# Four engine orders of an eight-core convolution and state-space kernel, laid anew

### What does this kernel compute?

```python
x = x + _L0_conv_ref(_gn(x), ...)   # mask about each channel's centre of mass, relu, 3x3 convolution
x = x + _L1_conv_ref(_gn(x), ...)   # FIR up by 2, bias, leaky relu, clip, FIR down by 2
x = x + _L2_conv_ref(_gn(x), ...)   # 1x1 and 2x2 convolutions to three resolutions, and at each
                                    # two selective scans, forward and backward:
                                    #   h = h * exp(delta * A) + delta * B * x;  y = sum(h * C)
                                    # then layer norms, silu gate, 1x1 convolution out
x = x + _L3_conv_ref(_gn(x), ...)   # as L1, with another bias
```

### Which lines change?

Only the four lists change. No operation, wait, buffer, tile or transfer is added or taken away; each operation stands once in the old list and once in the new. The diff, cut to three places of SyncE's list (the head, the stores of sample 0, the end) and two of VectorE's (the head, and the samples 1 to 3):

```diff
 SP_ORDER = """
-load.1@1 load.0@1 spill@0 load.0@2 load.1@2 sx.0.2@0 bcw.0@0 bl.0@0 sx.1.3@0 bcw.1@0 cl.0@0 bl.1@0 cl.1@0 bcw.2@0
-sx.2.2@0 sx.2.0@0 sx.2.3@0 sx.2.1@0 bl.2@0 bl.4@0 cl.2@0 bl.3@0 bl.5@0 cl.3@0 cl.5@0 cl.4@0 sx.3.1@0 sx.3.2@0 sx.3.0@0
...
-bcw.0@2 cl.9@1 cl.8@1 bcw.1@2 bcw.2@2 cl.0@2 sx.0.2@2 bl.1@2 bl.0@2 sx.1.3@2 cl.1@2 sx.2.2@2 sx.2.0@2 bl.3@2 store.0@0
-sx.2.1@2 sx.2.3@2 bl.2@2 bl.5@2 store.1@0 cl.3@2 bl.4@2 cl.2@2 cl.4@2 cl.5@2 back@1 bl.6@2 sx.3.1@2 sx.3.0@2 sx.3.2@2
...
+load.0@1 load.1@1 spill@0 load.1@2 sx.0.2@0 bcw.0@0 bl.0@0 sx.1.3@0 cl.0@0 bcw.1@0 bl.1@0 sx.2.2@0 cl.1@0 sx.2.3@0
+sx.2.1@0 bcw.2@0 sx.2.0@0 load.0@2 bl.3@0 bl.2@0 cl.2@0 bl.5@0 bl.4@0 cl.3@0 cl.5@0 cl.4@0 sx.3.2@0 sx.3.3@0 sx.3.0@0
...
+cl.8@1 cl.9@1 bcw.1@2 bcw.2@2 bl.0@2 bl.9@1 bl.1@2 sx.0.2@2 cl.0@2 sx.1.3@2 cl.1@2 sx.2.2@2 sx.2.0@2 store.0@0
+store.1@0 back@1 sx.2.1@2 sx.2.3@2 cl.2@2 bl.2@2 bl.3@2 bl.5@2 bl.4@2 cl.3@2 cl.5@2 cl.4@2 bl.6@2 sx.3.0@2 sx.3.1@2
...
 DVE_ORDER = """
-wv.1@0 ww.1@0 wu.0@0 ww.0@0 wu.1@0 wa.0@0 wb.0@0 wa.1@0 wa.2@0 wb.1@0 wb.2@0 kron.0@0 kron.1@0 wa.3@0 wb.3@0
...
-mr.1.1@1 ms.1@1 mc.1@1 mb.1@1 md.1@1 mx.1@1 kron.2@0 sp4.0@0 sp4.1@0 kron.3@0 db.0@0 sc.0.0@0 sc.1.0@0 hc.0@0 hc.1@0
...
+wv.1@0 ww.1@0 ww.0@0 wu.0@0 wu.1@0 wa.0@0 wa.1@0 wb.0@0 wb.1@0 wa.2@0 wb.2@0 kron.0@0 kron.1@0 kron.2@0 wa.3@0 wb.3@0
+cap.1.0.0@0 cap.1.0.1@0 cap.1.0.2@0 cap.1.0.3@0 cap.1.0.4@0 cap.1.0.5@0 cap.1.0.6@0 cap.1.0.7@0 cap.1.0.8@0 fold@0
+kron.3@0 fin.1.0.0@0 fin.1.0.1@0 cap.1.1.0@0 cap.1.1.1@0 cap.1.1.2@0 cap.1.1.3@0 cap.1.1.4@0 cap.1.1.5@0 mr.0.0@1
...
-sc.5.1@1 cap.1.0.2@2 db.4@1 hc.5@1 sc.6.0@1 cap.1.0.3@2 cap.1.0.4@2 cap.1.0.5@2 sp4.3@1 cap.1.0.6@2 db.5@1 cap.1.0.7@2
-sc.6.1@1 cap.1.0.8@2 mix.1.0@1 hc.6@1 mix.1.1@1 fin.1.0.0@2 cap.1.1.0@2 fin.1.0.1@2 cap.1.1.1@2 cap.1.1.2@2
...
+sc.4.1@2 sc.5.0@2 hc.4@2 sc.5.1@2 hc.5@2 db.4@2 sc.6.0@2 db.5@2 sp4.3@2 cap.1.0.0@3 cap.1.0.1@3 gate@1 cap.1.0.2@3
+sc.6.1@2 sc.7.0@2 sc.7.1@2 cap.1.0.3@3 mix.1.0@2 mix.1.1@2 hc.6@2 hc.7@2 cap.1.0.4@3 mix.1.2@2 cap.1.0.5@3 cap.1.0.6@3
...
```

More of the change, by code:

```diff
@@ L140 @@
[L140 to L164, removed]
@@ L190 @@
-turn.0.0.0@3 turn.0.0.1@3 turn.0.0.2@3 turn.0.0.3@3 down.0.1.8@2 gm1.1.1@3 up.0.0.0@3 up.0.0.1@3 up.0.0.2@3 up.0.0.3@3
-down.0.0.0@3 down.0.0.1@3 gm2.1.1@3 up.0.0.4@3 up.0.0.5@3 down.0.0.2@3 down.0.0.3@3 up.0.0.6@3 up.0.0.7@3 up.0.0.8@3
-down.0.0.4@3 down.0.0.5@3 turn.0.1.0@3 turn.0.1.1@3 down.0.0.6@3 turn.0.1.2@3 turn.0.1.3@3 down.0.0.7@3 down.0.0.8@3
-up.0.1.0@3 up.0.1.1@3 up.0.1.2@3 down.0.1.0@3 up.0.1.3@3 up.0.1.4@3 down.0.1.1@3 up.0.1.5@3 up.0.1.6@3 down.0.1.2@3
-up.0.1.7@3 down.0.1.3@3 down.0.1.4@3 down.0.1.5@3 up.0.1.8@3 down.0.1.6@3 down.0.1.7@3 down.0.1.8@3
+wc.3.3@0 turn.1.0.2@0 turn.1.0.3@0 wc.3.1@0 up.1.0.0@0 up.1.0.1@0 up.1.0.2@0 gm1.2.1@0 up.1.0.3@0 up.1.0.4@0
@@ new lines @@
+down.1.0.0@0 down.1.0.1@0 up.1.0.5@0 up.1.0.6@0 down.1.0.2@0 down.1.0.3@0 gm2.2.1@0 up.1.0.7@0 up.1.0.8@0 down.1.0.4@0
+down.1.0.5@0 turn.1.1.0@0 turn.1.1.1@0 down.1.0.6@0 turn.1.1.2@0 turn.1.1.3@0 down.1.0.7@0 gm1.0.0@1 down.1.0.8@0
+up.1.1.0@0 up.1.1.1@0 up.1.1.2@0 down.1.1.0@0 gm2.0.0@1 down.1.1.1@0 down.1.1.2@0 up.1.1.3@0 up.1.1.4@0 up.1.1.5@0
+up.1.1.6@0 up.1.1.7@0 up.1.1.8@0 down.1.1.3@0 down.1.1.4@0 down.1.1.5@0 down.1.1.6@0 gm2.0.1@1 down.1.1.7@0
+down.1.1.8@0 gm1.3.0@0 gm2.3.0@0 gm1.3.1@0 gm2.3.1@0 f1@0 f2@0 f3@0 v.0@0 conv.0.0@1 v.1@0 conv.0.1@1 bc.0@0
@@ new lines @@
+conv.0.2@1 bc.1@0 yi.0@0 yi.1@0 conv.0.3@1 v.2@0 conv.0.4@1 bc.2@0 red.0@0 red.1@0 conv.0.5@1 z@0 conv.1.0@1
+conv.1.1@1 conv.1.2@1 cen.0@0 conv.1.3@1 conv.1.4@1 conv.1.5@1 gm1.2.0@1 conv.2.0@1 var.0@0 gm2.2.0@1 red.2@0 red.3@0
+turn.1.0.0@1 turn.1.0.1@1 cen.1@0 turn.1.0.2@1 turn.1.0.3@1 conv.2.1@1 yi.2@0 up.1.0.0@1 up.1.0.1@1 up.1.0.2@1 var.1@0
+up.1.0.3@1 conv.3.0@1 v.3@0 conv.3.1@1 conv.3.2@1 conv.3.3@1 red.4@0 conv.2.2@1 conv.2.3@1 conv.3.4@1 conv.2.4@1
+conv.2.5@1 conv.3.5@1 red.5@0 up.1.0.4@1 down.1.0.0@1 gm1.2.1@1 gm1.0.0@2 gm2.0.0@2 down.1.0.1@1 down.1.0.2@1
@@ new lines @@
+gm2.2.1@1 gm1.0.1@2 down.1.0.3@1 down.1.0.4@1 up.1.0.5@1 up.1.0.6@1 up.1.0.7@1 turn.1.1.0@1 turn.1.1.1@1 turn.1.1.2@1
+up.1.0.8@1 down.1.0.5@1 down.1.0.6@1 down.1.0.7@1 down.1.0.8@1 turn.1.1.3@1 red.6@0 red.7@0 gm2.0.1@2 up.1.1.0@1
+up.1.1.1@1 up.1.1.2@1 up.1.1.3@1 up.1.1.4@1 down.1.1.0@1 cen.2@0 up.1.1.5@1 down.1.1.1@1 down.1.1.2@1 up.1.1.6@1
+up.1.1.7@1 up.1.1.8@1 down.1.1.3@1 down.1.1.4@1 down.1.1.5@1 gm1.3.0@1 down.1.1.6@1 down.1.1.7@1 down.1.1.8@1 var.2@0
+yi.3@0 conv.0.0@2 gm1.3.1@1 gm2.3.0@1 red.8@0 conv.0.1@2 gm2.3.1@1 conv.0.2@2 f1@1 f2@1 f3@1 red.9@0 bc.0@1 bc.1@1
@@ new lines @@
+conv.0.3@2 v.0@1 conv.0.4@2 conv.0.5@2 v.1@1 red.10@0 v.2@1 conv.1.0@2 conv.1.1@2 conv.1.2@2 red.11@0 conv.1.3@2
+cen.3@0 conv.1.4@2 var.3@0 yi.0@1 red.0@1 red.1@1 bc.2@1 yi.1@1 conv.1.5@2 cen.0@1 var.0@1 gm1.2.0@2 bo.0@0 conv.2.0@2
+bo.1@0 conv.2.1@2 z@1 conv.2.2@2 conv.2.3@2 gm2.2.0@2 red.2@1 conv.2.4@2 turn.1.0.0@2 turn.1.0.1@2 red.3@1
+turn.1.0.2@2 turn.1.0.3@2 conv.2.5@2 gm1.1.0@0 up.1.0.0@2 up.1.0.1@2 up.1.0.2@2 up.1.0.3@2 cen.1@1 conv.3.0@2
+conv.3.1@2 conv.3.2@2 var.1@1 yi.2@1 red.4@1 conv.3.3@2 gm1.1.1@0 conv.3.4@2 conv.3.5@2 v.3@1 down.1.0.0@2
@@ new lines @@
+down.1.0.1@2 gm1.2.1@2 red.5@1 up.1.0.4@2 gm2.2.1@2 down.1.0.2@2 up.1.0.5@2 up.1.0.6@2 down.1.0.3@2 down.1.0.4@2
+up.1.0.7@2 up.1.0.8@2 turn.1.1.0@2 turn.1.1.1@2 down.1.0.5@2 turn.1.1.2@2 turn.1.1.3@2 down.1.0.6@2 up.1.1.0@2
+up.1.1.1@2 down.1.0.7@2 down.1.0.8@2 up.1.1.2@2 up.1.1.3@2 up.1.1.4@2 up.1.1.5@2 down.1.1.0@2 down.1.1.1@2
+down.1.1.2@2 up.1.1.6@2 down.1.1.3@2 down.1.1.4@2 up.1.1.7@2 up.1.1.8@2 gm1.3.0@2 down.1.1.5@2 down.1.1.6@2
+down.1.1.7@2 gm2.3.0@2 down.1.1.8@2 red.6@1 red.7@1 gm1.3.1@2 cen.2@1 gm2.3.1@2 var.2@1 z@2 yi.3@1 f1@2 f2@2 gm2.1.0@0
@@ new lines @@
+gm1.0.0@3 gm1.0.1@3 f3@2 gm2.1.1@0 bc.0@2 red.8@1 gm2.0.0@3 bc.1@2 turn.0.0.0@0 turn.0.0.1@0 red.9@1 turn.0.0.2@0
+turn.0.0.3@0 bc.2@2 turn.0.1.0@0 turn.0.1.1@0 v.0@2 v.1@2 up.0.0.0@0 up.0.0.1@0 up.0.0.2@0 up.0.0.3@0 turn.0.1.2@0
+down.0.0.0@0 turn.0.1.3@0 gm2.0.1@3 down.0.0.1@0 up.0.0.4@0 up.0.0.5@0 down.0.0.2@0 down.0.0.3@0 up.0.0.6@0 up.0.0.7@0
+up.0.0.8@0 up.0.1.0@0 down.0.0.4@0 down.0.0.5@0 down.0.0.6@0 up.0.1.1@0 up.0.1.2@0 red.10@1 down.0.0.7@0 down.0.0.8@0
+red.11@1 up.0.1.3@0 up.0.1.4@0 yi.0@2 cen.3@1 up.0.1.5@0 down.0.1.0@0 down.0.1.1@0 down.0.1.2@0 v.2@2 down.0.1.3@0
@@ new lines @@
+up.0.1.6@0 up.0.1.7@0 var.3@1 up.0.1.8@0 down.0.1.4@0 down.0.1.5@0 down.0.1.6@0 down.0.1.7@0 down.0.1.8@0 red.0@2
+red.1@2 yi.1@2 conv.0.0@3 conv.0.1@3 conv.0.2@3 cen.0@2 conv.0.3@3 var.0@2 conv.0.4@3 conv.0.5@3 conv.1.0@3 red.2@2
+conv.1.1@3 conv.1.2@3 red.3@2 conv.1.3@3 conv.1.4@3 conv.1.5@3 conv.2.0@3 gm1.2.0@3 conv.2.1@3 gm2.2.0@3 conv.2.2@3
+yi.2@2 turn.1.0.0@3 turn.1.0.1@3 conv.2.3@3 cen.1@2 red.4@2 conv.2.4@3 conv.2.5@3 var.1@2 turn.1.0.2@3 turn.1.0.3@3
+red.5@2 up.1.0.0@3 up.1.0.1@3 v.3@2 up.1.0.2@3 up.1.0.3@3 conv.3.0@3 conv.3.1@3 bo.0@1 up.1.0.4@3 conv.3.2@3
@@ new lines @@
+conv.3.3@3 conv.3.4@3 conv.3.5@3 up.1.0.5@3 down.1.0.0@3 down.1.0.1@3 gm1.2.1@3 down.1.0.2@3 up.1.0.6@3 gm2.2.1@3
+red.6@2 red.7@2 up.1.0.7@3 up.1.0.8@3 down.1.0.3@3 down.1.0.4@3 down.1.0.5@3 down.1.0.6@3 turn.1.1.0@3 turn.1.1.1@3
+bo.1@1 turn.1.1.2@3 turn.1.1.3@3 down.1.0.7@3 down.1.0.8@3 yi.3@2 up.1.1.0@3 up.1.1.1@3 up.1.1.2@3 up.1.1.3@3
+up.1.1.4@3 up.1.1.5@3 down.1.1.0@3 down.1.1.1@3 down.1.1.2@3 up.1.1.6@3 up.1.1.7@3 up.1.1.8@3 down.1.1.3@3
+down.1.1.4@3 gm1.3.0@3 down.1.1.5@3 down.1.1.6@3 down.1.1.7@3 down.1.1.8@3 gm2.3.0@3 red.8@2 red.9@2 gm1.3.1@3 cen.2@2
@@ new lines @@
+var.2@2 gm2.3.1@3 gm1.1.0@1 f1@3 f2@3 f3@3 v.0@3 bc.0@3 gm1.1.1@1 bc.1@3 v.1@3 red.10@2 red.11@2 v.2@3 yi.0@3 cen.3@2
+red.0@3 red.1@3 bc.2@3 cen.0@3 yi.1@3 var.3@2 var.0@3 z@3 gm2.1.0@1 turn.0.0.0@1 turn.0.0.1@1 turn.0.0.2@1 gm2.1.1@1
+red.2@3 turn.0.0.3@1 red.3@3 up.0.0.0@1 up.0.0.1@1 up.0.0.2@1 up.0.0.3@1 cen.1@3 up.0.0.4@1 down.0.0.0@1 yi.2@3
+down.0.0.1@1 down.0.0.2@1 up.0.0.5@1 up.0.0.6@1 var.1@3 turn.0.1.0@1 turn.0.1.1@1 red.4@3 down.0.0.3@1 turn.0.1.2@1
+turn.0.1.3@1 v.3@3 red.5@3 up.0.0.7@1 down.0.0.4@1 up.0.0.8@1 down.0.0.5@1 down.0.0.6@1 down.0.0.7@1 down.0.0.8@1
@@ new lines @@
+up.0.1.0@1 up.0.1.1@1 up.0.1.2@1 up.0.1.3@1 up.0.1.4@1 down.0.1.0@1 down.0.1.1@1 down.0.1.2@1 down.0.1.3@1 up.0.1.5@1
+up.0.1.6@1 up.0.1.7@1 red.6@3 up.0.1.8@1 down.0.1.4@1 down.0.1.5@1 down.0.1.6@1 down.0.1.7@1 down.0.1.8@1 red.7@3
+cen.2@3 var.2@3 bo.0@2 yi.3@3 gm1.1.0@2 gm2.1.0@2 bo.1@2 turn.0.0.0@2 turn.0.0.1@2 turn.0.0.2@2 turn.0.0.3@2 gm1.1.1@2
+red.8@3 up.0.0.0@2 up.0.0.1@2 up.0.0.2@2 red.9@3 gm2.1.1@2 up.0.0.3@2 up.0.0.4@2 down.0.0.0@2 down.0.0.1@2
+turn.0.1.0@2 turn.0.1.1@2 down.0.0.2@2 turn.0.1.2@2 turn.0.1.3@2 down.0.0.3@2 down.0.0.4@2 up.0.0.5@2 up.0.0.6@2
@@ new lines @@
+up.0.0.7@2 up.0.0.8@2 red.10@3 up.0.1.0@2 up.0.1.1@2 down.0.0.5@2 down.0.0.6@2 up.0.1.2@2 up.0.1.3@2 down.0.0.7@2
+down.0.0.8@2 up.0.1.4@2 up.0.1.5@2 red.11@3 down.0.1.0@2 cen.3@3 down.0.1.1@2 down.0.1.2@2 var.3@3 up.0.1.6@2
```

(51 more changed lines are left out.)

156 lines of the change are left out of this document (44 added, 112 removed).

### Where does the old version spend its time?

How to read it: one execution, slowest core, us unless ns; L and a number is a source line. 1 busy time by engine, 2 the same in 40 slices (tenths; PEclk the granted TensorE clock), 3 DMA queues, 4 the chain that set the end, 5 groups by cost and what they waited for, 6 DMA issues and landing times.

```text
span 849.9 us, 11261 instructions; the slowest of 8 cores (838.1 to 849.9 us)
## 1 busy us (share of the span) xinstructions
PE 731.3 (86%) x4164; PEld 495.7 (58%) x4164; DVE 723.4 (85%) x670; ACT 544.1 (64%) x1095; POOL 1.8 (0%) x5
## 2 busy tenths in 40 slices
...
GB/s 222 133 1 1 77 71 202 62 72 152 81 95 72 122 178 58 47 180 153 48 41 57 128 101 141 135 89 92 0 112 131 129 58 144 141 76 1 20 20 39
...
## 3 DMA queue, kind: packets, MB, share of 16 engines
...
## 4 chain that ended last, share of the span: by engine, by line
PE 32%; DVE 28%; issue 18%; DMA 11%; ACT 10%; SPq 2%; DVEq 0%; ACTq 0%
DVE hb L1571 12%; PE ps L906 8%; PE ps L928 7%; DMA dx_t<-dx 6%; DVE hb L1587 5%; PE ps L871 4%; DVE hb L1553 4%; DMA b_t<-scr 3%; PE ps L842 2%; PE ps L884 2%; ACT da L1293 2%; DVE ys L1452 2%; PE ps L1025 2%; ACT da L1288 2%; PE ps L962 1%
## 5 line engine op out<-in xcount | busy, mean ns | idle before, releaser
L1571 DVE TENSOR_TENSOR_SCAN hb<-da,hb 128x1570 f32<-128x1570 f32 (+2 forms) x88 | 286.0, 3275 | 5.1 <-ACT da L1288 3.5
L928 PEld LDWEIGHTS ps<-down_k,ys 121*128 121x128 f32 x1152 | 141.8, 197 | 29.4 <-DVE ys L1452 11.5
L928 PE MATMUL ps<-down_k,ys 121*128 121x66 f32 (+2 forms) x1152 | 145.9, 280 | 15.0 <-DVE ys L1452 12.4
L906 PE MATMUL ps<-xt,up_k 123*121 123x256 f32 (+2 forms) x512 | 149.8, 434 | 10.3 <-ACT ys L1202 5.5
L842 PE MATMUL ps<-pad,conv_w 128*128 128x392 f32 x432 | 151.2, 497 | 1.1 <-ACT pad L1182 1.1
L1293 ACT ACTIVATE da<-dx_t,a_neg 128x784 f32<-128x784 f32 x128 | 114.0, 942 | 49.0 <-DVE hb L1571 30.2
L1587 DVE TENSOR_TENSOR hb<-hb,c_t 128x3136 f32<-128x3136 f32 (+1 forms) x48 | 143.5, 3008 | 0.2
L1202 ACT ACTIVATE ys<-ps 121x512 f32<-121x512 f32 x144 | 84.0, 593 | 79.9 <-PE ps L906 61.8
L1553 DVE TENSOR_TENSOR hb<-dx_t,b_t 128x3136 f32<-128x3136 f32 x32 | 109.0, 3418 | 13.2 <-PE ps L1025 5.0
L842 PEld LDWEIGHTS ps<-pad,conv_w 128*128 128x128 f32 x432 | 80.7, 190 | 61.3 <-issue 5.2
L906 PEld LDWEIGHTS ps<-xt,up_k 123*121 123x121 f32 x512 | 83.8, 192 | 54.1 <-ACT ys L1202 23.5
...
...
## 6 DMA issues: line engine op xcount, KB each, us to landing
...
```

Of the source, the lines that this page charges most:

```text
L906: mm = nc.tensor.matmul(out[0:KP, at:at + len(tiles) * P], up_k[1 - p][0:KP + 2, 4 * a + b, :], x16[0:KP + 2, pa[0]:pa[-1] + 1:2, pb[0]:pb ...
L928: mm = nc.tensor.matmul(img(ps[:, reg, 0:17 * WW])[:, h + h0:h + h1, w + w0:w + w1], ys[0:KP, y % NY, at + n * P:at + (n + 1) * P], down_k ...
L1571: nc.vector.tensor_tensor_scan(h, a, b, 0.0, ALU.mult, ALU.add).then_inc(scan_done, 1)
```

### How long did it take before?

| | |
|---|---|
| time, median of 3 | 849.33 us |
| profiled execution, time / span of its slowest core | 851.72 us / 849.9 us |
| spans of the 8 cores | 838.1 to 849.9 us |
| VectorE busy | 723.4 us (85%) |
| TensorE busy | 731.3 us (86%) |
| ScalarE busy | 544.1 us (64%) |
| mean granted TensorE clock, slowest core | 0.937 |
| scans (L1571) | 88, 286.0 us, 3275 ns each |
| `cap` (L1452) | 144, 56.9 us, 422 ns each |

### What was expected?

The prediction took VectorE to bound the long middle, with head and tail as chains. From 849.3 us it took 8 us for the middle and 1 us for head and tail: 840 us, range 830 to 852 us.

### Did it help?

Slower: a run takes 1.7% more time than it did.

The changed kernel takes 863.73 us against 849.04 us in the same comparison: ratio 1.0174, 95% interval 1.0154 to 1.0194. It is slower by 1.7%, some 15 us. The profiled execution took 863.72 us, its slowest core 861.9 us (core 3; before, core 0).

What follows compares the result with a forecast made beforehand.

Steps and rivals of the forecast that it cites:

- VectorE bounds the middle: Between 113 and 420 us VectorE is busy 292.39 of 307 us; the change removes none of its 723.4 us of work.
- the order can mend the single waits: Middle: single waits for ScalarE's scan input (4.6 us), TensorE's buffer (4.2 us) and late decays (1.7 us) are mendable order faults.
- a quarter of VectorE's 32 idle us in the middle comes back (8 us): Middle, up to 790 us: some 32 us idle over 677 us; filling holes opens smaller ones, so only 8 us gained.
- the moved loads and stores are not on the path in the middle: Middle: the transfers that the change moves were taken to be off the path; no us were given to them.
- head and tail gain about 1 us: First 113 us and the 60 us tail: both are chains that gain little, together 1 us.
- moving the tap matrices into the idle head gains little: Head: `kron.2` and `kron.3` fill VectorE's idle time, but where they stood VectorE was waiting for the scan input anyhow.
- The way named to the other side: Middle: `cap` among the scans meets ScalarE late, about 1 us each for 20; 869 us; slower by over 2% had chance 0.05.

### Why was the prediction wrong?

The forecast was a gain of 9 us, to 840 us with a range of 830 to 852 us; the kernel became slower, 863.73 us.

**The main cause.** The new SyncE list puts eight operations per sample in another order, those with which the full-resolution scans begin: the write of the B and C rows to DRAM, four 784 KB spreads of the scan input, two reads of B rows and one of C rows. VectorE's `db`, which multiplies the scan input by the B rows, then waits for rows that are still under way. Two runs show it from either side. With the eight back in their old order and all else of the change kept, the ratio to the kernel before fell from 1.0174 to 1.0077, some 8 us. With those eight alone put in the new order into the kernel before, its time rose to 863.64 us, ratio 1.0158 (1.0125 to 1.0191), some 13 us. The two sizes differ by 5 us, so what the eight cost depends on the lists around them. Over the eight cores the waits for B rows in the full-resolution units were 0 to 3.4 us before, 14.1 to 21.7 us in the changed kernel, 5.3 to 10.3 us with the eight back and 14.5 to 18.5 us with the eight alone.

In sample 0 the write took 13.2 us from issue to landing behind three spreads and 3.2 us ahead of them. In sample 1 it took 8.9 us for 2.6 us, and was issued late, as the spread that now stands first waited 11.5 us for the last mix of sample 0. In samples 2 and 3 the write keeps its place and only the reads go out later, behind stores, spreads or the other B read. Which of these weighs most wasn't separated, as the eight were always moved together.

The TensorE clock doesn't explain the loss. Among cores with a mean granted clock of 0.934 to 0.940 the span was some 845 us on average in the kernel before, 857.6 us in the changed one and 857.1 us with the eight alone.

SyncE's transfers share their way: 29,708 of 29,762 packets ran on one queue (q1). The Trainium skill, "DMA: Bandwidth & Descriptors", section "Queues, rings and completion order", says that SyncE owns one row of rings, one ring on each of the 16 DMA engines, and that each engine takes the descriptors of a ring in order. The trace agrees: a 196 KB write behind three spreads took 10 us more to land than one ahead of them.

**That VectorE bounds the middle** held. Its work stayed 723 us, and from 113 us to the last scan unit's end it idled 47.1 us where it had idled 34.4 us; the span grew by nearly as much, 12.0 us.

**That the order can mend the single waits, and that a quarter of VectorE's 32 idle us in the middle comes back (8 us),** is the term that failed in sign: the idle time grew by 12.8 us. Waits for B rows rose by 23.3 us on the slowest core, from 4.2 to 27.5 us, and all other idle time in the middle fell by some 10.5 us, from 30.2 to 19.6 us. Named waits are among what fell: the 4.2 us for TensorE's reductions and the 1.7 us for late decays are gone between 113 and 420 us. How much of the fall the new order earned, and how much comes of other engines catching up while VectorE waits for B rows, wasn't separated; with the eight operations put back the idle time apart from B rows was 26.5 us, nearer to the old 30.2 us. The forecast gave the new waits no bound.

Of the 23.3 us, 5.0 us are not SyncE's doing. They lie in the two small units of each sample, mostly at the first `db`, where VectorE used to build tap matrices (3.2 us) while its B rows came. These moved away, and the wait came to light without `db` beginning later. Over the eight cores the two units' waits were 4.5 to 5.8 us with SyncE's old list put back under the new compute lists, and 0.8 to 2.4 us with SyncE's new list on the old compute lists.

**That the moved loads and stores are not on the path in the middle** is the step that failed outright. It was judged from the old trace, in which transfers end few of VectorE's waits (B rows 4.2 us in all). That the rows landed in time there was the work of the old order, which issued write and read early enough: the first full-resolution B read of sample 0 landed only some 3 us before `db` read it. The diff showed the write of sample 0 moving from ahead of the spreads to behind three of them, and SyncE's order deserved a term of its own: two transfers in a row, the write and the read-back, behind spreads that take 12.4 us each to land (median on the page before).

**That head and tail gain about 1 us** came out as nothing: the first `db` began at 120.6 to 122.1 us over the eight cores before and at 120.4 to 122.5 us after, and the tail stayed at some 62 us. That moving the tap matrices into the idle head gains little was right: VectorE now waits 9.6 us for the first scan input, where it waited 3.7 us, and 4.65 us for the first B rows, where it waited 0.81 us.

**The way named to the other side,** `cap` (the clip behind ScalarE's leaky relu) meeting ScalarE late among the scans at 20 us, isn't what happened: between 113 us and the tail (from 790 us before, from 800 us after) `cap` waited 0.9 us for ScalarE, where it had waited 4.1 us. The kernel was slower by another road.

**What stays open.** With the eight operations and two further places (a store and a read-back among the spreads of sample 2, the last full-resolution group of sample 0) in the old order, the kernel was at 852.57 us, ratio 1.0045. Whether the last 0.45% lies in what is still new in SyncE's list or in the compute lists wasn't separated. What is left goes along with a lower clock: this kernel's cores had a mean granted clock of 0.935 where the kernel before had 0.944 in the same comparison, and among cores at 0.934 to 0.940 both took 844.8 us on average. What lowers the clock no run shows. No run with the new compute lists was faster than the kernel before.

### What carries over to other kernels?

When lists of several engines are laid anew, ask first of every transfer that moved what now stands ahead of it on its queue, and whether something is read back through DRAM behind it: here a 196 KB write behind three spreads landed after 13.2 us instead of 3.2 us, and its reader can't be issued before that. A wait that is short in the old trace may be short because of the very order that is being changed, so its size is no bound. A wait for a transfer can also grow with no transfer late, when work that stood in front of it is moved away; compare when the waiting instruction begins. And where lists were laid together, swapping one whole list can break the fit and leave the cause open, as it did twice here; move a few operations inside a list, in both directions.

### What had not been expected

A whole list swapped on its own can be far worse than either kernel: SyncE's new list on the old compute lists took 901.77 us, ratio 1.0603, with 45.2 us of waiting for B rows in the full-resolution units, and its old list on the new compute lists was no better (1.0193) than the change itself. And a position at the head of SyncE's list can hold much behind it: in sample 1 one spread waited 11.5 us for the last mix of the sample before, and the write of the rows, issued at 296.15 us before, went out at 312.48 us.
